# Operand and weight transfers sent behind the placement of the maxima on SyncE's queue, in a patch tower with attention and experts

### Which function is being tuned?

```python
h = _L0_tok_ref(x, L0_tok_W)                      # (4, 1024, 64)
h = h + _L0_attn_ref(_layernorm(h), ...)          # state space mixer
h = h + _L0_ffn_ref(_layernorm(h), ...)
...
# _L0_ffn_ref
q = q * cos + _rotate_half(q) * sin
k = k * cos + _rotate_half(k) * sin
scores = jnp.einsum('bhtd,bhsd->bhts', q, k) / jnp.sqrt(jnp.float32(HD))
scores = jnp.where(causal[None, None], scores, jnp.float32(-1e+30))
att = jax.nn.softmax(scores, axis=-1)
y = jnp.einsum('bhts,bhsd->bhtd', att, v).transpose(0, 2, 1, 3).reshape(Bx, Tx, Cx)
x = x + y @ wo.T
...
for e in range(NE):
    hh = jax.nn.silu(flat @ w1[e].T) * (flat @ w3[e].T)
    out = out + weights[:, e:e + 1] * (hh @ w2[e].T)
```

### What does the change do?

SyncE's program is reordered, with no transfer added, dropped or changed in size. Before, it issued the operands of batches 0, 1, 2 and 3, then the first placement of maxima, then the three expert weights, and then the list of moves. Now the operands of batch 2 follow the first placement, and those of batch 3 and the expert weights follow the second one, in the list of moves.

```diff
--- before.py
+++ after.py
@@ -45,6 +45,7 @@
 DUOS = BATCH * EPAIRS
 DTURNS = 2 * HTILES
 TURNS = DUOS * DTURNS
+LATE_MOVES = (1,)
 EARLY_UPS = (6, 2, 1)
 LAG = DTURNS + 2
 NEG = -1e30
@@ -395,11 +396,6 @@
             stack_keys(0)
             stack_queries(sp, 1)
             stack_keys(1)
-            sp.wait_ge(rot_split, len(rot_items))
-            for b in (2, 3):
-                stack_queries(sp, b)
-                stack_keys(b)
-
             def maxima_to_queries(k):
 
                 b, half = HALVES[k]
@@ -447,15 +443,27 @@
                                      w_dram[e:e + 1, TOK * b + HALF * c:TOK * b + HALF * (c + 1)].broadcast_to([CHAN, HALF])
                                      ).then_inc(gates_in[b][e // 2], 16)
 
+            def late_operands(b):
+                sp.wait_ge(rot_split, len(rot_items))
+                stack_queries(sp, b)
+                stack_keys(b)
+
+            def expert_weights(_):
+                sp.wait_ge(v_ready, 2)
+                sp.dma_start(w_raw[0:CHAN], w1_d).then_inc(moe_w_in, 16)
+                sp.dma_start(w_raw[CHAN:P], w3_d).then_inc(moe_w_in, 16)
+                sp.dma_start(w2.rearrange("p q s o -> p (q s o)"), w2_d).then_inc(w2_in, 16)
+
             maxima_to_queries(0)
-            sp.wait_ge(v_ready, 2)
-            sp.dma_start(w_raw[0:CHAN], w1_d).then_inc(moe_w_in, 16)
-            sp.dma_start(w_raw[CHAN:P], w3_d).then_inc(moe_w_in, 16)
-            sp.dma_start(w2.rearrange("p q s o -> p (q s o)"), w2_d).then_inc(w2_in, 16)
+            late_operands(2)
 
             moves = [(CHAIN_AT["var", 0, 1] + 12, tokens, 0)]
             for n in range(NSTEP):
-                moves += [(n, maxima_to_queries, slot[1]) for slot in ring_after.get(n, []) if slot[0] == "turn" and slot[1]]
+                for slot in ring_after.get(n, []):
+                    if slot[0] == "turn" and slot[1]:
+                        moves.append((n, maxima_to_queries, slot[1]))
+                        if slot[1] in LATE_MOVES:
+                            moves += [(n, late_operands, 3), (n, expert_weights, None)][:2]
                 moves += [(n - 3, denominators, k) for k in dens_at.get(n, [])]
             for n, move, k in sorted(moves, key=lambda m: m[0]):
                 move(k)
```

### What did one profiled run look like?

One profiled execution on the slowest core, in us unless ns is written; L12 is line 12 of the kernel. 1 busy time (PEld: TensorE's weight loads), 2 busy tenths in 40 slices (PEclk: granted clock), 3 DMA queues, 4 the chain that ended last, 5 costly groups with the idle time before them and its releaser, 6 DMA issues. The chain is left out here.

```text
span 432.6 us, 7074 instructions
## 1 busy us (share of the span) xinstructions
PE 375.0 (87%) x2686; PEld 197.1 (46%) x2686; DVE 268.5 (62%) x461; ACT 216.8 (50%) x331; POOL 123.1 (28%) x104
## 2 busy tenths in 40 slices
PE   1999986835868959999999998889989899999996
PEld 1765431201326734554543443344446546555554
DVE  0012483582387847979879868636868677567472
ACT  1014732612772123558777688977475336445340
POOL 1007970000026001122125326421409044053060
PEclk9999986866798555969999999999999899999999
DMA  7960000030005781000000000646605404720101
GB/s 269 436 256 24 2 0 0 0 98 1 1 0 142 187 197 38 0 16 14 14 4 15 1 15 14 137 92 198 192 2 113 100 12 136 208 74 2 26 1 26
DMA packets 15517, 33.09 MB, mean 76 GB/s; under 512 B 7084, under 2 KB 7340, under 8 KB 14972
## 3 DMA queue, kind: packets, MB, share of 16 engines
q1 hardware_dynamic: 11676, 30.76, 24.0%
q10 hardware_dynamic: 3808, 1.87, 1.5%
HBM read 21.35 MB, written 1.18 MB: 52 GB/s over the span
## 5 line engine op out<-in xcount | busy, mean ns | idle before, releaser
L1023 DVE TENSOR_REDUCE small<-ps 128x1 f32<-128x512 f32 (+3 forms) x160 | 91.9, 631 | 24.3 <-PE ps L1355 23.6
L803 ACT ACTIVATE early<-ps 128x1024 f32<-128x1024 f32 (+3 forms) x96 | 74.5, 809 | 42.2 <-PE ps L1374 40.8
L837 ACT ACTIVATE early<-ps 128x512 f32<-128x512 f32 x96 | 56.5, 599 | 62.8 <-PE ps L1430 56.3
L1430 PE MATMUL ps<-QT,KT 64*128 64x512 f32 x384 | 69.7, 408 | 2.7 <-ACT early L837 2.5
L1187 PE MATMUL ps<-work,params 128*128 128x512 f32 (+2 forms) x104 | 50.9, 695 | 16.7 <-DVE work L916 10.3
L1355 PE MATMUL ps<-KT,QT 64*128 64x512 f32 (+3 forms) x192 | 63.8, 468 | 0.2
L1374 PE MATMUL ps<-QT,KT 64*128 64x512 f32 (+3 forms) x192 | 49.4, 415 | 7.0 <-DMA QT<-placing 5.1
L1430 PEld LDWEIGHTS ps<-QT,KT 64*128 64x128 f32 x384 | 37.9, 184 | 27.4 <-issue 17.7
L537 POOL TENSOR_SCALAR_AFFINE_SELECT early<-early 128x512 f32<-128x512 f32 x32 | 20.5, 641 | 103.4 <-ACT early L803 103.4
L1390 PE MATMUL ps<-early 128*32 128x512 f32 (+3 forms) x384 | 43.0, 528 | 0.3 <-ACT work L774 0.3
L1355 PEld LDWEIGHTS ps<-KT,QT 64*128 64x128 f32 x192 | 33.6, 222 | 14.7 <-DVE small L1023 12.8
(11 more groups left out here) (170 smaller groups left out, 556.8 us busy)
## 6 DMA issues: line engine op xcount, KB each, us to landing
early<-routing_weights SPq DMA_DIRECT2D x64, 128.0 KB, 3.1
early<-in_x SPq DMA_DIRECT2D x2, 2304.0 KB, 17.1
early<-in_x SPq DMA_DIRECT2D x2, 2048.0 KB, 12.8
QT<-high SPq DMA_DIRECT2D x16, 128.0 KB, 2.8
QT<-high SPq DMA_DIRECT2D x8, 256.0 KB, 4.7
QT<-low SPq DMA_DIRECT2D x8, 256.0 KB, 5.0
KT<-kparts SPq DMA_DIRECT2D x12, 128.0 KB, 2.8
work<-in_rope SPq DMA_DIRECT2D x2, 512.0 KB, 4.8
```

What stands on the lines that cost most here:

```text
L803: act.activation(PT[:, G % 4, 2 * a:2 * a + 2, 0:w], ps[:, bank:bank + 2, 0:w], ACT.Exp, scale=float(HD) ** -0.5).then_inc(probs_ready, 1)
L837: act.activation(silu1[:, n % 4, :], ps[:, n % 3, :], ACT.Silu).then_inc(silu_ready, 1)
L1023: dve.tensor_reduce(dst, src, AX.X, ALU.max).then_inc(maxed, 1)
L1430: return pe.matmul(ps[:, bank, :], w[rows, q, i, :], cut(t[b], c)[rows], start=term == 0, stop=term == 2)
```

### How fast was the old version?

| what | value |
|---|---|
| median of 3 runs | 433.54 us (433.29 to 436.24) |
| profiled execution | 434.29 us, span 432.6 us |
| TensorE matmuls busy | 375.0 us (87% of the span) |
| VectorE busy | 268.5 us (62%) |
| ScalarE busy | 216.8 us (50%) |
| GpSimd busy | 123.1 us (28%) |
| mean granted TensorE clock | 0.909 |
| score maxima (L1023) on VectorE | 91.9 us, 160 instructions |

### Did it help?

The kernel now needs 1.1% less time.

The changed kernel took 427.57 us (median of 4 runs, 426.39 to 432.28), beside 434.89 us for the kernel before in the same comparison (433.29 to 437.55). The ratio is 0.9893, 95% interval 0.9844 to 0.9941: faster, by 2.6 to 6.8 us (434.89 times 0.0059 and times 0.0156). The profiled execution took 428.3 us, span 426.6 us, at a mean granted clock of 0.904. Busy times are nearly those of before: PE 374.5, DVE 268.0, ACT 216.8, POOL 123.0 us. So no engine has less work; the idle time went.

What follows compares the result with a forecast made beforehand. The prediction took the start of the score stage to be bound by the first placement's turn in SyncE's issue order. 433.5 less 5.1 for the wait gave 428.4, less 0.4 for the clock 428.0 us; 8 in 10 between 424.5 and 430.3.

Steps and rivals of the forecast that it cites:

- The step on what bounds the stretch: Start of the score stage: the first placement waits its turn in SyncE's order behind eighteen transfers, idling TensorE 5.08 us.
- The step on what follows the wait: After the first probability matmuls' wait: every engine was idle in the gap, so what follows moves forward whole.
- The size: Gain from TensorE's wait for the first placement vanishing at the start of the score stage: 5.1 us off 433.5 us.
- The term for the clock: Around the gap: without idle time TensorE's clock may rise sooner, worth perhaps 1 to 3 us; 0.4 us taken.
- The strongest way to a slower end: Denser work keeps TensorE at half clock some 20 us longer, giving about 438 us; chance of slower 0.04.

### Why was the prediction right, and where its terms were off?

The main cause: TensorE's wait for the first placed maxima is gone. In the kernel before, the first probability matmul stood 5.08 us idle, "<-DMA QT<-placing", with the maxima long staged; in the changed kernel it follows the last score matmul directly. The stretch from the first to the second staging of maxima fell from 13.95 to 8.42 us, which is 5.53 of the 6.0 us by which the profiled span fell. With the nine transfers of batch 2 put between the staging and the placement, and nothing else altered, a wait of 4.09 us came back and the kernel took 433.8 us, ratio 1.0016 to the kernel before.

The step on what bounds the stretch held. It was said that the placement is late by its turn to be issued and not by data. Every arrangement that let it out at once, or within 0.7 us of the staging, had the 8.42 us; every one that left nine or more issues of 0.6 us between had 12.96 to 14.31 us. Traffic taken out of the stretch had no part: the 433.8 us above came with batch 3 and the weights still late. Nor had bytes in front of the first placement: with batch 2 issued ahead of the staging as before, and batch 3 and the weights late, the kernel took 428.5 us, ratio 0.9895. One detail was off: it was said that the placement waits behind the eighteen transfers of batches 2 and 3. Those of batch 2 were issued by 149.74 us, 0.51 us after the staging; only the nine of batch 3 made the wait.

The step on what follows the wait held too: all engines stood in the gap, so the work behind it moved forward whole. From the fourth staging to the end the two kernels take 230.43 and 230.65 us.

The size was 5.1 us for the wait; the stretch gave 5.53 us. The profile's idle time is reckoned from the modelled end of the last score matmul, and without the wait the first probability matmul starts 0.04 us after that score matmul starts (151.39 and 151.35 us), instead of after its end. That overlap was not in the sum; that it makes the 0.45 us between the two figures was argued and not isolated.

The term for the clock, 0.4 us of gain, was wrong in sign in the profiled executions and had a reason that fell. The clock came back at about 164 instead of 172 us and the stretch from the second to the third staging gained 0.86 us, but a longer spell at half clock took 1.39 us in the next one: 0.5 us lost. One profiled execution of each kernel cannot settle it, as the mean granted clock was 0.904 to 0.922 over the four runs of the changed kernel. And it was said that without an idle gap the clock may rise sooner, while with eleven extra matmuls in the gap, TensorE busy in 153.35 to 158.24 us, the clock came back near 172 us as before and the kernel took 434.4 us, ratio 1.0035. Why it rises when it does stays open. Where the clock was up at a wait, it did fall: in the kernel with all transfers issued right behind the first placement it went from 1.00 to 0.50 at about 168.9 us, inside a wait of 3.28 us. By the Trainium skill, page "TensorE: Matmul & The Clock Gate", section "HAM oscillation — how this bites in real kernels", waits on transfers that are long enough throw TensorE back to the slow clock. The trace of this kernel agrees, but a wait is not the only thing before a fall: near 185 us in the kernel before, and near 177 us in the changed one, the clock fell to 0.50 with TensorE busy 1.89 of the 2 us and no wait for a transfer. In the kernel before, the clock was at 0.50 already, so its wait had nothing to lose.

The strongest way to a slower end was said to be this clock, with some 20 us more at half clock and a time of about 438 us. It did not come true for this change, but the mechanism exists, and the change's second part is what keeps away from it. With batches 2 and 3 and the weights all issued right behind the first placement the kernel took 438.2 us, slower than before: the second placement landed 4.6 us after its issues, behind 1,280 KB of weights (two transfers of 384 KB and one of 512 KB), TensorE waited 3.28 us, and the clock stayed at 0.50 for some 24 us (168 to 170 us at 0.72, 192 to 194 us at 0.80, 0.50 between). The price of the half clock was set too high, though: 20 us of it were to cost 10 us, while about 13.6 us of it cost the changed kernel 3.6 us against the same stretch at full clock (21.32 against 17.76 us). With batch 3 up front and only the weights behind the second placement it took 428.6 us, and no wait was left. So of what goes behind the second placement, only the weights need to. The prediction saw half of this second constraint: it checked that batch 2's issues are over before the second placement is staged (they were, at 154.85 us against 155.84 us), but it gave no price for the weights in front of that placement. The Trainium skill, page "DMA: Bandwidth & Descriptors", section "Queues, rings and completion order", has each DMA engine take the descriptors of a ring in ring order. The traces agree: with the weights in front the placement landed 4.6 us after its issues, at 170.1 us, as the last weight transfer did (issued at 163.73 us, 6.4 us to its landing); with no weights in front it was 1.5 us (issues over at 156.9, TensorE released at 158.4 us before the change).

The medians differ by more than the wait, 434.89 to 427.57 us, 7.3 us, but the interval of the ratio is 2.6 to 6.8 us, with 4.7 us in its middle. So that the forecast of 428.0 us lies within 0.5 us of the measured 427.57 us is in part luck: what was forecast is a gain of 5.5 us from 433.5 us. Single executions scatter by several us for reasons that the change does not touch: the time to the first staging was 146.0 to 150.1 us over eight kernels with the same work of the engines up to there. What moves it was not settled. That the half clock alone makes the remaining 4.0 us of the 7.28 us lost in the stretch with the second wait was argued from the granted clock and not isolated.

### What carries over to other kernels?

On a queue that is issued in program order, a tiny transfer that the next stage needs must stand ahead of bulk whose first use is far off; find it by comparing when its source was ready with when it was issued, and move only what stands in that interval. Then look for the next small transfer behind the bulk that was moved: here the second placement would have lost more than the first gained. Issues that fit into time that the queue spends waiting anyway cost nothing that could be measured here (428.5 us with batch 2 issued in such time, 427.6 us with it moved), so not every transfer has to move.

### What did the runs show of the hardware?

The cost of bulk ahead of a small transfer had two parts here. The first is about 0.6 us of issue for each transfer on SyncE's queue, nearly the same for all sizes in this stretch: transfers of 128 KB took a median of 0.60 us, three of 384 to 512 KB 0.59 to 0.65 us each. The second is the landing, and it went by how fast the bytes in front were handed over and not by their sum. Nine operand transfers, 1,152 KB issued in 5.9 us, left the 8 KB placement behind them landing 1.5 us after its issues; three weight transfers, 1,280 KB issued in 1.9 us, made it 4.6 us. As an estimate, at the 194 GB/s of the kernel before from 152 to 156 us, the first lot needs about 6 us, as long as its issues took, and the second nearly 7 us, five more than its issues took. Whether the weights' other source has a part in this was not tested.

In the kernel before and in the changed one TensorE ran at a granted clock of 0.50 (1.2 GHz) from 136 to 138 us until about 172 and 164 us, although it was busy in 3.84 us or more of every 4 us from 140 to 152 us. Filling the gap that followed in the kernel before left the clock's return near 172 us. The second spell at half clock, between the third and the fourth staging, came in some profiled executions and not in others: that stretch, with the same 132 matmuls, took 17.76 us in three kernels, where the clock was 1.00 throughout, 19.93 and 20.08 us with a spell of about 6.8 us, 20.20 us with one of about 9 us, and 21.32 and 21.34 us with one of about 13.6 us. A difference of 3.6 us between two executions thus went with the clock alone, which is why the stretch with the wait was compared and not only the span.
